# Routed expert rows added to token rows in DRAM by accumulating transfers, in a decoder layer on one core

### What is the reference?

```python
xt = layernorm(x).reshape(-1, D)
scores = softmax(xt @ gate_w.T)
idx = top_k(scores + gate_b, 2)[1]
cw = sum(one_hot(idx, 8) * scores[idx][..., None], axis=1)
a = swiglu((xt @ w1.T + b1) * (xt @ w3.T + b3))        # for each of 8 experts
y = a @ w2.T + b2
routed = einsum('te,etd->td', cw, y)
shared = swiglu((xt @ sw1.T + sb1) * (xt @ sw3.T + sb3)) @ sw2.T + sb2
out = x + routed + shared
```

### What does the change do?

A routed tile's rows are no longer stored in ys and gathered afterwards; each tile adds its 128 rows to the tokens' rows of x2 in DRAM by an indirect transfer that accumulates, issued by GpSimd, one after the other. Slots that no pair fills must then have a row to add to: x2 and xn get 128 spare rows, and the map's blank holds the number of a spare row in place of zero, so it is stored in the order of its rows, 64 bytes a packet, behind the first batches' loads. The shared expert's five first batches run before the experts and the last three behind; the finished rows of the first five are copied from x2 to the output.

```diff
+EARLY = 5
...
 # route, SyncE
-                sp.wait_ge(zeros_done, 1)
-                sp.dma_start(scratch["map"].rearrange("(p i) c -> p (i c)", p=P), zeros[:]).then_inc(zeros_out, 16)
+                sp.wait_ge(blank_0, 1)
+                for name in ("xn", "x2"):
+                    sp.dma_start(scratch[name][B * S:], blank[:].rearrange("p i c -> p (i c)")[:, 0:D]
+                                 ).then_inc(spare_out, 16)
                 for b in range(B):
                     if b + 2 < B:
                         load_rows(b + 2)
                     load_weights(b + 1)
+                    if b == 1:
+                        sp.wait_ge(blank_done, 1)
+                        sp.dma_start(scratch["map"].rearrange("(i p) c -> p i c", p=P), blank[:]).then_inc(blank_out, 16)
...
 # shared_half
-    N = B // 2
+    LO, N = (0, EARLY) if first else (EARLY, B - EARLY)
...
+                if not first:
+                    for b in range(LO):
+                        sp.dma_start(rows(orow, b), rows(scratch["x2"], b)).then_inc(passed_on, 16)
...
-                else:
-                    for b in range(B):
-                        if b >= 2:
-                            pool.wait_ge(sum_done, b - 1)
-                        for n in range(2):
-                            for t in range(TT):
-                                i = b * TT + t
-                                pool.indirect_dma_start(ab[:, b % 2, n, t], None, scratch["ys"],
-                                                        bass.IndirectOffsetOnAxis(ap=k["slots"][:, n, i:i + 1], axis=0)
-                                                        ).then_inc(ab_in[b % 2], 16)
...
-                def combine(b):
...
 # experts, GpSimd
-                for i in range(ROUTED):
-                    if i >= R:
-                        pool.wait_ge(xturned, i - R + 1)
-                    pool.indirect_dma_start(xg[:, i % R], None, scratch["xn"],
-                                            bass.IndirectOffsetOnAxis(ap=tok[:, i:i + 1], axis=0)
-                                            ).then_inc(x_in[i % R], 16)
+                for i in range(ROUTED + ADD):
+                    if i < ROUTED:
+                        if i >= R:
+                            pool.wait_ge(xturned, i - R + 1)
+                        pool.indirect_dma_start(xg[:, i % R], None, scratch["xn"],
+                                                bass.IndirectOffsetOnAxis(ap=tok[:, i:i + 1], axis=0)
+                                                ).then_inc(x_in[i % R], 16)
+                    m = i - ADD
+                    if m >= 0:
+
+                        pool.wait_ge(ysb_done, m + 1)
+                        if m > 0:
+                            pool.wait_ge(added, 16 * m)
+                        pool.indirect_dma_start(scratch["x2"], bass.IndirectOffsetOnAxis(ap=tok[:, m:m + 1], axis=0),
+                                                ysb[:, m % R], None, compute_op=ALU.add).then_inc(added, 16)
+                pool.wait_ge(added, 16 * ROUTED)
...
 # experts, VectorE (ADD = 9; R = 4 buffers of ysb)
-                        wait_if(dve, y_out[qq], 16 * jj)
+                        if not isinstance(i, int) or i >= R:
+                            dve.wait_ge(added, 16 * (i - R + 1))
```

More of the change, by code:

```diff
@@ L1302, in route @@
         x2b = s.sb("x2b", [P, TT, D])
-        zeros = s.sb("zeros", [P, ROUTED * MAPW])
+        blank = s.sb("blank", [P, ROUTED, MAPW])
+        spare = s.sb("spare", [P, ROUTED], I32)
         oT, xnT = (s.sb(n, [P, DK, S]) for n in ("oT", "xnT"))
@@ L1315, in route @@
         xn_out = [s.sem(f"xn_out{i}") for i in range(2)]
-        (x2_out, zeros_out, zeros_done, xb_done, o_turned, xn_turned, tp_free, at_done, x2_done, x2b_done, stats_done,
+        (x2_out, blank_out, spare_out, blank_0, spare_done, blank_done, xb_done, o_turned, xn_turned, tp_free, at_done, x2_done, x2b_done, stats_done,
          mv_done, sd_done, rstd_done, xn_done, gate_done, lg_done, raw_in, w_turned, w_kept) = (
             s.sem(n) for n in (
-                "x2_out", "zeros_out", "zeros_done", "xb_done", "o_turned", "xn_turned", "tp_free", "at_done",
+                "x2_out", "blank_out", "spare_out", "blank_0", "spare_done", "blank_done", "xb_done", "o_turned", "xn_turned", "tp_free", "at_done",
                 "x2_done", "x2b_done", "stats_done", "mv_done", "sd_done", "rstd_done", "xn_done", "gate_done",
@@ L1362, in _ @@
                     load_weights(b + 1)
-                sp.wait_ge(zeros_out, 16)
+                    if b == 1:
+                        sp.wait_ge(blank_done, 1)
+                        sp.dma_start(scratch["map"].rearrange("(i p) c -> p i c", p=P), blank[:]).then_inc(blank_out, 16)
+                sp.wait_ge(blank_out, 16)
             @block.gpsimd
             def _(pool):
-                nc.gpsimd.memset(zeros[:], 0.0).then_inc(zeros_done, 1)
+                nc.gpsimd.memset(blank[:], 0.0).then_inc(blank_0, 1)
+                nc.gpsimd.iota(spare[:], pattern=[[0, ROUTED]], base=B * S, channel_multiplier=1).then_inc(spare_done, 1)
                 def add_bias(b):
@@ L1389, in _ @@
                 add_bias(1)
+                pool.wait_ge(spare_out, 32)
+                pool.wait_ge(spare_done, 1)
+                nc.gpsimd.tensor_copy(blank[:, :, 0], spare[:]).then_inc(blank_done, 1)
                 for b in range(B):
@@ L1704, in shared_half @@
         a = s.sb("a", [P, 2, MF, S])
-        NR = 2 if first else 4
+        NR = 2
         res = s.sb("res", [P, NR, TT, D])
@@ L1711, in shared_half @@
                                          "g_done", "sg_done", "l_done", "gs_done", "a_done", "y_done", "res_done"))
-        if first:
-            mapped = s.sem("mapped")
-        else:
-            ab = s.sb("ab", [P, 2, 2, TT, D])
-            ab_in = [s.sem(f"ab_in{i}") for i in range(2)]
-            sum1_done, sum_done = s.sem("sum1_done"), s.sem("sum_done")
+        mapped, passed_on = s.sem("mapped"), s.sem("passed_on")
         def rows(a_, b):
@@ L1732, in load, with load_res @@
                         sp.wait_ge(turned, n)
[L1733 to L1738, removed]
+                    sp.dma_start(xin[:], rows(scratch["xn"], LO + n)).then_inc(x_in, 16)
+                def load_res(n):
+                    if n >= NR:
+                        sp.wait_ge(r_out[n % NR], n // NR * 16)
+                    sp.dma_start(res[:, n % NR], rows(scratch["x2"], LO + n)).then_inc(res_in[n % NR], 16)
@@ L1740, in _ @@
                 load(0)
-                for b in range(NR):
-                    load_res(b)
                 load(1)
-                load(2)
[L1745 to L1754, removed]
-                    for b in range(B):
[L1756 to L1763, removed]
+                for n in range(NR):
+                    load_res(n)
@@ new lines, in _ @@
+                if not first:
+                    for b in range(LO):
+                        sp.dma_start(rows(orow, b), rows(scratch["x2"], b)).then_inc(passed_on, 16)
+                load(2)
+                for n in range(N):
+                    if 3 + n < N:
+                        load(3 + n)
+                    sp.wait_ge(res_done, 2 * n + 2)
+                    sp.dma_start(rows(scratch["x2"] if first else orow, LO + n), res[:, n % NR]).then_inc(r_out[n % NR], 16)
+                    if n + NR < N:
+                        load_res(n + NR)
@@ L1765, in _ @@
+                for i in range(NR):
+                    sp.wait_ge(r_out[i], 16 * len(range(i, N, NR)))
+                if not first:
+                    sp.wait_ge(passed_on, 16 * LO)
             @block.gpsimd
@@ L1887, in keep_y @@
                 def keep_y(n):
-                    b = half * N + n
-                    dve.wait_ge(res_in[b % NR], b // NR * 16 + 16)
+                    dve.wait_ge(res_in[n % NR], n // NR * 16 + 16)
                     for i in range(2):
                         dve.wait_ge(y_done, n * TT + 2 * i + 2)
-                        r = flat(res[:, b % NR, 2 * i:2 * i + 2])
+                        r = flat(res[:, n % NR, 2 * i:2 * i + 2])
                         nc.vector.tensor_tensor(r, yp[:, i], r, ALU.add).then_inc(res_done, 1)
-                def combine(b):
[L1897 to L1905, removed]
                 for n in range(N):
                     second_of(n, 0)
-                    if not first and n > 0:
-                        combine(2 * n - 1)
                     second_of(n, 1)
@@ L1915, in _ @@
                     second_of(n, 2)
-                    if not first:
-                        combine(2 * n)
                     second_of(n, 3)
@@ L1920, in _ @@
                 keep_y(N - 1)
-                if not first:
-                    combine(B - 1)
         s.end()
@@ L1929, in experts @@
     R = 4
-    UP, GATE, DOWN, STORE = 1, 2, 4, 9
+    UP, GATE, DOWN, ADD = 1, 2, 4, 9
     with ExitStack() as c:
@@ L1944, in experts @@
```

(8 more changed lines are left out.)

### Where does the old version spend its time?

How to read it: one execution, slowest core, us unless ns; L and a number is a source line. 1 busy time by engine, 2 the same in 40 slices (tenths; PEclk the granted TensorE clock), 3 DMA queues, 4 the chain that set the end, 5 groups by cost and what they waited for, 6 DMA issues and landing times. The chain is left out here.

```text
span 1986.8 us, 39794 instructions
## 1 busy us (share of the span) xinstructions
PE 1708.5 (86%) x10124; PEld 1013.0 (51%) x10125; DVE 1364.6 (69%) x3897; ACT 1036.2 (52%) x2065; POOL 541.6 (27%) x700
## 2 busy tenths in 40 slices
PE   5883899999969959999999999787296999999986
PEld 3552444444446636565556555476253555555544
DVE  3674677777626748899889999444443777887745
ACT  1332566666635549999999999534131222222221
POOL 0113112121215421133213321155075212121066
PEclk9985899999989989999999999899598999999989
DMA  4998455554447653434333443278122111111174
GB/s 130 270 265 200 88 95 98 92 101 89 69 136 245 220 161 78 102 67 101 91 98 66 101 99 83 61 246 273 39 79 65 53 55 55 55 55 55 45 229 152
DMA packets 361335, 231.71 MB, mean 117 GB/s; under 512 B 220260, under 2 KB 335340, under 8 KB 361196
## 3 DMA queue, kind: packets, MB, share of 16 engines
q1 hardware_dynamic: 339892, 162.22, 32.0%
q0 software_dynamic: 21376, 68.70, 12.0%
HBM read 150.69 MB, written 79.76 MB: 116 GB/s over the span
## 5 line engine op out<-in xcount | busy, mean ns | idle before, releaser
L703 DVE CUSTOM_DVE_ANT_0 xa_neg<-xa_sc,kx_bias 128x512 f32<-128x512 f32 x512 | 337.3, 687 | 63.7 <-PE xa_sc L658 55.3
L750 ACT ACTIVATE xa_prob<-xa_neg,xa_nmax 128x512 f32<-128x512 f32 x512 | 352.5, 722 | 28.1 <-DVE xa_nmax L703 25.1
L668 PE MATMUL xa_ptp<-k_ident,xa_prob 128*128 128x128 f32 x2048 | 314.0, 276 | 3.0 <-ACT xa_prob L750 2.0
L668 PEld LDWEIGHTS xa_ptp<-k_ident,xa_prob 128*128 128x128 f32 x2048 | 251.2, 142 | 65.4 <-issue 20.5
L1011 DVE CUSTOM_DVE_ANT_0 sa_neg<-sa_sc,kf_causal 128x128 f32<-128x128 f32 (+3 forms) x512 | 232.5, 488 | 69.6 <-PE sa_sc L945 62.4
L1045 ACT ACTIVATE sa_pT<-sa_st 128x512 f32<-128x512 f32 (+3 forms) x512 | 204.6, 439 | 131.1 <-PE sa_st L973 91.7
L2048 PE MATMUL ex_hp<-xk_w,ex_xgT 128*128 x576 | 261.1, 596 | 0.0
L658 PE MATMUL xa_sc<-xa_ks,xa_qs 96*128 96x512 bf16 x512 | 198.5, 388 | 28.8 <-DMA xa_ks<-scratch_parts 28.7
L736 ACT COPY xa_pT<-xa_ptp 128x512 f32<-128x512 f32 x320 | 183.2, 573 | 0.0
L945 PE MATMUL sa_sc<-sa_ks,sa_qs 96*128 96x128 bf16 (+3 forms) x512 | 154.2, 313 | 19.3 <-DMA sa_ks<-scratch_parts 17.8
L2048 PEld LDWEIGHTS ex_hp<-xk_w,ex_xgT 128*128 128x128 f32 x576 | 104.7, 192 | 104.6 <-issue 104.6
(11 more groups left out here) (244 smaller groups left out, 2910.4 us busy)
## 6 DMA issues: line engine op xcount, KB each, us to landing
scratch_qkv<-ps_qkv SPq DMA_DIRECT2D x32, 384.0 KB, 3.0
scratch_parts<-ps_parts POOLq DMA_DIRECT2D x32, 384.0 KB, 3.8
scratch_parts<-pc_parts POOLq DMA_DIRECT2D x32, 384.0 KB, 2.7
scratch_ys<-ex_ysb SPq DMA_DIRECT2D x72, 128.0 KB, 1.7
ps_src<-scratch_qkv SPq DMA_DIRECT2D x64, 128.0 KB, 4.3
kx_mask<-in_mask_Bx1xSxS_ik_dram SPq DMA_DIRECT2D x8, 1024.0 KB
rt_raw<-in_L_ffn_w_dram SPq DMA_DIRECT2D x16, 512.0 KB
sa_qs<-scratch_parts SPq DMA_DIRECT2D x32, 192.0 KB, 3.0
```

What stands on the lines that cost most here:

```text
L668: last = nc.tensor.transpose(ptp[:, i % NPT, kt * P:(kt + 1) * P], prob[:, i % NP_, kt * P:(kt + 1) * P], k["ident"][:])
L703: nc.vector.tensor_tensor_reduce(out=neg[:, j % NA], in0=sc[:, bank_of(j)], in1=bias[:, t], scale=-1.0, scalar=HUGE, op0=ALU.add, op1=ALU. ...
L750: nc.scalar.activation(prob[:, j % NP_], neg[:, j % NA], ACT.Exp, bias=nmax[:, j % NM:j % NM + 1], scale=-1.0).then_inc(prob_done, 1)
```

### How fast was the old version?

| | |
|---|---|
| time, median of 3 runs | 1982.52 us (1981.02 to 1986.88) |
| profiled execution, its time | 1989.46 us |
| profiled execution, its span | 1986.8 us |
| TensorE busy in the span | 1708.5 us (86%) |
| GpSimd busy in the span | 541.6 us (27%) |
| routing, 1283 to 1409 us | TensorE 90.28 us, DMA share 0.71, 232 GB/s |
| assigning, 1409 to 1437 us | VectorE 23.62 us |
| first shared stage, 1437 to 1521 us | TensorE 75.39 us, GpSimd 64.25 us, DMA share 0.25 |
| experts, 1536 to 1889 us | TensorE 344.70 us, GpSimd 68.15 us, DMA share 0.18 |
| second shared stage, 1889 to 1987 us | TensorE 77.52 us, GpSimd 65.95 us, DMA share 0.62 |

### Faster or slower?

New time over old: 1.0085, so slower.

The changed kernel takes 1999.92 us (median of 7 runs, 1994.78 to 2005.34) against 1982.52 us: the ratio is 1.0085, 95% interval 1.0067 to 1.0103, so it is slower by 0.9%. The profiled execution took 1999.77 us, its span is 1998.2 us.

The account below looks back on a forecast made before the run. DMA led routing (71% busy), TensorE the shared stages and experts, except that GpSimd's gathers paced the second shared stage. Terms of -9.8, +6 and +13 sum to about +9, giving 1992 us, 8 in 10 between 1974 and 2022.

Parts of the forecast that it names:

- three terms: Whole kernel: shared stages -9.8 us, experts +6, routing +13, together about +9.
- Shared stages: Both shared stages: the first gains a batch, +18.1 us, the second loses one and its gathers; together -9.8.
- a batch moves 18.1 us from the second stage to the first: Shared stages: TensorE takes 18.1 us a batch, so the first stage gets +18.1 and the second -18.1.
- the 64 map writes as no longer mattering: First shared stage: its 64 map writes end with the fourth batch, so no longer matter; no time was given.
- 9.8 were forecast: Second shared stage: 7.3 us goes with the gathers and 2.5 with the two last additions.
- pace the batches: Second shared stage before the change: GpSimd's 64 gathers, 1.3 us apart, set the pace of the batches.
- Experts: End of the experts: last four tiles come 1.9 us apart, so adds end about 6 us later than stores did.
- The period of the chain: Experts: an add landing like a gather, 2.7 us, gives a period of 3.5 to 4, under the tile's 4.7.
- Routing: Routing: the map's blank in 9,216 packets of 64 bytes, ahead of the loads behind it, costs +13 us.
- taken down from 28 us: Routing: 28 us at 48 ns a packet on 16 engines; smaller packets and idle time bring it to +13.

### Why the prediction held, and which of its terms were off

The kernel got slower by 17.4 us because two new costs outweigh what the missing gathers and the new division save. The larger is the end of the experts: the adds run one after the other and end late, so the second shared stage starts 18.9 us after the last tile's rows in place of 2.8. With the adds of the four empty last tiles left out the kernel took 1981.81 us in place of 1999.92. The smaller is the map's blank in 64-byte packets: with it stored in long packets alone the kernel took 1986.66 us. With both edits it took 1969.16 us against 1982.52 before.

The prediction was 1992 us, from three terms that sum to +9. That the kernel gets slower was right, and so were the signs of all three. The sum was about half of the 17.4 us measured. The term that failed in size is the end of the experts, 10 us too small; the two others erred by about 2 us each the other way.

- **Shared stages, forecast -9.8, measured -12.1** (the first grew by 14.3 us, the second lost 26.4). The step "a batch moves 18.1 us from the second stage to the first" held for TensorE: a batch takes 18.06 us. The first stage still grew by only 14.3 in place of 18.1, because of a step that the prediction missed: it dropped the 64 map writes as no longer mattering, and gave nothing back for their having closed that stage with four batches. The map's load then came 8.8 us behind the start of the last write (GpSimd's and SyncE's timeline before):

```profile
1520.52 0.97 POOL L1770 DMA_INDIRECT scratch_map<-xk_pay,k_slots  x1 [0.30 <-issue]
```

```profile
1529.33 0.34 SPq L1982 DMA_DIRECT2D ex_mraw<-scratch_map  x1
```

With five batches the writes end long before, and the load comes 4.2 us behind the last store's issue:

```profile
1547.57 0.36 SPq L1758 DMA_DIRECT2D scratch_x<-sh_res  x1
1551.76 0.34 SPq L1953 DMA_DIRECT2D ex_mraw<-scratch_map  x1
```

At the same 4.2 us behind its last store's issue at 1522.06 the load of before could have come 3.1 us earlier, by this estimate, so it was the map writes that held it. From the end of TensorE's last products to this load it is 8.0 us before and 5.0 after, which is most of the difference between 18.1 and 14.3. In the second stage the gathers went with what they cost, 8.3 us besides the batch where 9.8 were forecast. That they "pace the batches" was too strong, as two batches of TensorE lie 18.06 us apart there as well (1919.91 to 1937.97). VectorE waited for them four times, 12.3 us in all, and only TensorE's last products came late by more than 0.2 us: they waited 7.95 us, and wait 2.70 now, as in the first stage. VectorE's wait ahead of those products, before:

```profile
1969.02 1.23 DVE L1903 TENSOR_TENSOR sh_res<-sh_res,sh_ab 128x1024 f32<-128x1024 f32 x1 [3.44 <-DMA sh_ab<-scratch_ys,k_slots]
```

- **Experts, forecast +6, measured +16.0 at their end and -0.8 in their tiles.** The mechanism was the forecast one, adds that wait for each other and trail the last tiles, and the term was mis-sized. The period of the chain was estimated at 3.5 to 4 us from the gather's landing, 2.7 us; an add lands in 3.8, and from one add's start to the next it measured 4.5 (1.56 us busy on GpSimd, 3.0 waiting). That is only 0.2 us under the tile's 4.7, so that the adds didn't pace all 72 tiles was a near thing. What was left out of the term is what follows the last add: 9.1 us from its start to the next stage's first load, where the stores of before let that load come 2.8 us behind the tile's rows. With two adds under way the last add started 2.5 us behind the rows in place of 9.7, and those 9.1 us stayed.
- **Routing, forecast +13, measured +11.2 in the trace and 13.3 by the run with long packets.** The packets stand ahead of the loads in SyncE's queue: the load behind them took 10.18 us to issue, 0.43 with long packets. The term had been taken down from 28 us, which is what the 9,216 packets would cost at the 48 ns of a packet of mostly 1 KB. Taking it down was right; that 13 came so near is in part luck, since no row stood between 28 and 13. The price by engine time, which the term started from, is smaller still: in routing SyncE's queue held each of the 16 DMA engines for 53.3% of 136.5 us, and for 51.6% of 129.9 with long packets, from which I estimate about 6 us an engine for the short packets. By this estimate the standing queue cost more than the packets' own time.

The store of short packets took 13.6 us to land, the long one 7.0. The Trainium skill, page "DMA: Bandwidth & Descriptors", section "Specifications", states that below 512 B a transfer does a read-modify-write and misses line rate. The trace agrees that 64-byte packets are slow for their bytes, and doesn't show by what mechanism.

That each add waits for the one before matters where two tiles hold rows of the same token. The Trainium skill, page "DMA: Bandwidth & Descriptors", section "Rules for kernel authors", says that an accumulating transfer reads its destination and writes it later, that another write in between is lost, and to wait for the earlier transfer's semaphore. No run here leaves that wait out on one tensor, so the traces show its price, 4.5 us an add, and not what would be lost.

### What carries over to other kernels?

Work that goes off an engine into a chain of transfers cost nothing here while the chain's period, 4.5 us, was under the loop's 4.7, and its whole lag at the loop's end: count the end of such a chain from its last transfer to the next stage's first load, and stop it early where its last items are known to be empty. A store of many short packets was paid by the load behind it in the same queue, 10.18 us, even though its own issue took 0.47. And moving work between two stages wins only what the division frees, here the stage end that the map writes had held and the gathers at the end of the second stage.

### What did the runs show of the hardware beyond what was expected?

A stage that ended with GpSimd's indirect transfers opened the next one late. From the start of the last such transfer to the next stage's first load it took 9.14, 9.13 and 9.34 us in the three kernels in which the last add came after the last rows (the changed one, the one with two adds under way, the one with long packets), and 8.8 us behind the map writes of the kernel before; SyncE's store of 512 KB allowed the next load 4.2 us after its own issue. As the next add of a chain starts 4.5 us after the one before, landing accounts for about half of the 9.1. What fills the other half, between the landing and the next stage's first load, no run here takes apart, and it stays open.
